# A graph network's row gathers: the padding rows of the edge table are not fetched, and the gather loops are cut differently

### What does this kernel compute?

```python
def _gcn_layer(x, W, b, edge_weight, edge_src, edge_dst):
    support = x @ W
    msgs = support[edge_src] * edge_weight[:, None]
    agg = jax.ops.segment_sum(msgs, edge_dst, num_segments=N_NODES)
    return agg + b
h = jax.nn.elu(_gcn_layer(layernorm(x), W1, b1, edge_weight, src, dst))
h = jax.nn.elu(_gcn_layer(h, W2, b2, edge_weight, src, dst))
x = x + h
# then, on xf = layernorm(x):
H = gelu(xf @ W1 + b1);  probs = softmax(H @ Wg + bg);  e = argmax(probs)
x = x + probs[e] * (H @ Wd[e] + bd[e])
```

### Which lines change?

For the first half of each layer the number of gathers per group is cut to those that hold real edges: FIRST_GATHERS is [1, 3, 4, 4] in place of four each, so four gathers fewer in a layer of 1,568. The group of padding alone keeps one. The parts of the slots left unfetched are set to zero once, on GpSimd, before anything else uses them. All waits on the counts of slots 0 and 1 are lowered by what was left out (48 and 16). GpSimd's loops, formerly two iterations (four halves) a round with the odd halves behind the loop, now do the first two halves of a layer as straight code and then four halves a round: 3 rounds and 20 rounds in layer 0 (before: 4 and 19), 24 in layer 1 (before: 24).

```diff
+    FIRST_GATHERS = [max(1, -(-(E - (NG - 1 - u) * GE) // P)) if E < (NG - u) * GE else T for u in range(HALF)]
+    FEWER = [T - n for n in FIRST_GATHERS] + [0] * HALF
...
-        NCONST = 10
+        NCONST = 10 + sum(n > 0 for n in FEWER)
...
+            for u in range(HALF):
+                if FEWER[u]:
+                    pool.memset(rows[:, u, FIRST_GATHERS[u]:T, :], 0.0).then_inc(s_const, 1)
...
-            def gathers(layer, source, i, par, half):
+            def gathers(layer, source, h, quarter, first=False):
+
+                half = quarter % 2
                 for u in range(HALF):
                     s = half * HALF + u
                     if u == 0:
-                        hold(pool, s_idx[layer], 2 * i + half + 1)
-                    hold(pool, s_mm[layer], SLOTS * i + s + 1)
-                    for t in range(T):
-                        at = idx[:, 2 * par + half, u, t:t + 1]
+                        hold(pool, s_idx[layer], h + 1)
+                    hold(pool, s_mm[layer], HALF * h + u + 1)
+                    for t in range(FIRST_GATHERS[u] if first else T):
+                        at = idx[:, quarter, u, t:t + 1]
                         pool.indirect_dma_start(rows[:, s, t, :], None, source,
                                                 bass.IndirectOffsetOnAxis(at, 0))\
                             .then_inc(s_gath[layer][s], 16)
...
+            def halves(layer, source, low, high):
+                for h in range(low, high):
+                    gathers(layer, source, h, h % 4)
+
+            def rounds(layer, source, low, high):
+
+                with pool.Fori(low // 4, high // 4) as r:
+                    for n in range(4):
+                        gathers(layer, source, 4 * r + (low % 4 + n), (low + n) % 4)
+
+            RAWH = 2 * RAWI + 1
+            LOOPS = (RAWH - 2) // 4 * 4 + 2
             pool.wait_ge(s_tcopied, 3 * GCH)
-            with pool.Fori(0, RAWI // 2) as q:
-                for par in range(2):
-                    iteration(0, x, 2 * q + par, par)
-            gathers(0, x, RAWI, RAWI % 2, 0)
+            gathers(0, x, 0, 0, first=True)
+            halves(0, x, 1, 2)
+            rounds(0, x, 2, LOOPS)
+            halves(0, x, LOOPS, RAWH)
             pool.wait_ge(s_xst, 16 * LNC + 1)
-            gathers(0, xn_d, RAWI, RAWI % 2, 1)
-            iteration(0, xn_d, RAWI + 1, (RAWI + 1) % 2)
-            with pool.Fori(RAWI // 2 + 1, ITERS // 2) as q:
-                for par in range(2):
-                    iteration(0, xn_d, 2 * q + par, par)
-            iteration(0, xn_d, ITERS - 1, (ITERS - 1) % 2)
+            halves(0, xn_d, RAWH, RAWH + 1)
+            rounds(0, xn_d, RAWH + 1, NH)
 
             pool.wait_ge(s_h1st, 16 * NB)
-            with pool.Fori(0, ITERS // 2) as q:
-                for par in range(2):
-                    iteration(1, h1_d, 2 * q + par, par)
-            iteration(1, h1_d, ITERS - 1, (ITERS - 1) % 2)
+            gathers(1, h1_d, 0, 0, first=True)
+            halves(1, h1_d, 1, 2)
+            rounds(1, h1_d, 2, NH)
...
-                    dve.wait_ge(s_gath[0][s + n], value)
+                    dve.wait_ge(s_gath[0][s + n], value - 16 * FEWER[s + n])
...
-                        dve.wait_ge(s_gath[0][s], 16 * T * ITERS)
+                        dve.wait_ge(s_gath[0][s], 16 * (T * ITERS - FEWER[s]))
...
-                    pe.wait_ge(s_gath[layer][half * HALF + u], 16 * T * (i + 1))
+                    pe.wait_ge(s_gath[layer][half * HALF + u], (i + 1) * (16 * T) - 16 * FEWER[half * HALF + u])
```

More of the change, by code:

```diff
@@ L95, in bass_gnn_then_routed_ffn @@
     assert NB == LNC * LNT and LNC == 2 * (RAWI - 1) and RAWI % 2 == 0 and LNC == 14 and NT % RING == 1 and NH < P
-    assert ITERS % 2 == 1 and ITERS > RAWI + 2
+    assert ITERS % 2 == 1 and ITERS > RAWI + 2 and RAWI % 4 == 0 and E > (NG - SLOTS) * GE
     xn_d = nc.dram_tensor("xn_scratch", [N, C], f32, kind="Internal").ap()
@@ L540, in gathers @@
                             .then_inc(s_gath[layer][s], 16)
-            def iteration(layer, source, i, par):
-                for half in range(2):
-                    gathers(layer, source, i, par, half)
+            def halves(layer, source, low, high):
[7 more added lines that the diff above has]
+            LOOPS = (RAWH - 2) // 4 * 4 + 2
             pool.wait_ge(s_tcopied, 3 * GCH)
-            with pool.Fori(0, RAWI // 2) as q:
-                for par in range(2):
-                    iteration(0, x, 2 * q + par, par)
-            gathers(0, x, RAWI, RAWI % 2, 0)
+            gathers(0, x, 0, 0, first=True)
+            halves(0, x, 1, 2)
+            rounds(0, x, 2, LOOPS)
+            halves(0, x, LOOPS, RAWH)
             pool.wait_ge(s_xst, 16 * LNC + 1)
-            gathers(0, xn_d, RAWI, RAWI % 2, 1)
-            iteration(0, xn_d, RAWI + 1, (RAWI + 1) % 2)
-            with pool.Fori(RAWI // 2 + 1, ITERS // 2) as q:
-                for par in range(2):
-                    iteration(0, xn_d, 2 * q + par, par)
-            iteration(0, xn_d, ITERS - 1, (ITERS - 1) % 2)
+            halves(0, xn_d, RAWH, RAWH + 1)
+            rounds(0, xn_d, RAWH + 1, NH)
             pool.wait_ge(s_h1st, 16 * NB)
-            with pool.Fori(0, ITERS // 2) as q:
-                for par in range(2):
-                    iteration(1, h1_d, 2 * q + par, par)
-            iteration(1, h1_d, ITERS - 1, (ITERS - 1) % 2)
+            gathers(1, h1_d, 0, 0, first=True)
+            halves(1, h1_d, 1, 2)
+            rounds(1, h1_d, 2, NH)
             pool.wait_ge(s_payst, 16 * NB)
```

### What did one profiled run look like?

One profiled execution on the slowest core, in us unless ns is written; L12 is line 12 of the kernel. 1 busy time (PEld: TensorE's weight loads), 2 busy tenths in 40 slices (PEclk: granted clock), 3 DMA queues, 4 the chain that ended last, 5 costly groups with the idle time before them and its releaser, 6 DMA issues.

```text
span 4601.4 us, 85184 instructions
## 1 busy us (share of the span) xinstructions
PE 3503.2 (76%) x21451; PEld 3293.4 (72%) x21452; DVE 2046.0 (44%) x7189; ACT 1224.6 (27%) x2040; POOL 3291.7 (72%) x3470
## 2 busy tenths in 40 slices
PE   4556767677666777668888888878878888769998
PEld 4555666666666666658787878878878787758887
DVE  6766433333333333334545454544444454453333
ACT  5554111000000000004433333333333333241111
POOL 6766777777777777767777777777777777616665
PEclk7667776666666666658888898888898888889999
DMA  5554443333333333334444444444444444345554
GB/s 162 180 175 127 119 119 115 113 111 113 112 113 113 112 112 113 112 95 129 149 144 143 146 147 145 142 147 144 143 145 146 145 143 146 120 140 178 177 177 149
DMA packets 248436, 628.04 MB, mean 136 GB/s; under 512 B 66407, under 2 KB 113142, under 8 KB 247742
## 3 DMA queue, kind: packets, MB, share of 16 engines
q0 software_dynamic: 174048, 492.93, 37.0%
q1 hardware_dynamic: 69646, 103.75, 6.3%
q10 hardware_dynamic: 4176, 26.61, 1.6%
HBM read 520.27 MB, written 103.73 MB: 136 GB/s over the span
## 4 chain that ended last, share of the span: by engine, by line
POOL 57%; issue 22%; PE 10%; DVE 6%; DMA 2%; POOLq 1%; ACT 1%; DVEq 1%; ACTq 0%; SPq 0%
POOL rows L538 54%; PE pA L1457 4%; PE pA L1316 3%; DVE LG L969 2%; DVE S L909 1%; POOL aggT L572 1%; POOL gates L577 1%; DMA rows<-h_scratch,idx 1%; DMA rows<-xn_scratch,idx 1%; PE pB L1357 1%; DVE LG L989 1%; POOL out_dram L582 1%; POOLq L358 1%; PE pC L1339 1%; PE pC L1447 0%
## 5 line engine op out<-in xcount | busy, mean ns | idle before, releaser
L1316 PE MATMUL pA<-S,rows 128*128 128x96 f32 x12544 | 2100.7, 341 | 1000.6 <-DMA rows<-xn_scratch,idx 399.2
L1316 PEld LDWEIGHTS pA<-S,rows 128*128 128x128 f32 x12544 | 1995.4, 252 | 1113.6 <-issue 388.4
L538 POOL DMA_INDIRECT rows<-h_scratch,idx x1568 | 1492.9, 952 | 495.1 <-issue 488.1
L538 POOL DMA_INDIRECT rows<-xn_scratch,idx x1296 | 1228.4, 948 | 397.7 <-issue 391.0
L909 DVE TENSOR_SCALAR S<-iota_p,tdst,twgt 128x96 f32<-128x96 f32 x3168 | 866.5, 349 | 1.5 <-issue 1.2
L960 DVE TENSOR_TENSOR aggT<-aggT,pA 128x192 f32 x784 | 274.9, 351 | 1052.8 <-PE pA L1316 869.0
L1009 DVE TENSOR_TENSOR zb<-pZ,brow 128x256 f32<-128x256 f32 x198 | 84.1, 425 | 850.4 <-issue 563.5
L1357 PE MATMUL pB<-work,w 128*128 128x128 f32 x3232 | 385.6, 278 | 0.0
L628 ACT ACTIVATE stage<-aggT 128x256 f32 x196 | 81.7, 417 | 1133.5 <-DVE aggT L960 1042.5
L1457 PE MATMUL pA<-aggT,work 128*128 x1680 | 382.3, 381 | 0.0
L1357 PEld LDWEIGHTS pB<-work,w 128*128 128x128 f32 x3232 | 369.0, 192 | 0.0
(11 more groups left out here) (188 smaller groups left out, 2556.6 us busy)
## 6 DMA issues: line engine op xcount, KB each, us to landing
pay_scratch<-work SPq DMA_DIRECT2D x98, 512.0 KB
rows<-h_scratch,idx POOLq DMA_INDIRECT x1568
rows<-xn_scratch,idx POOLq DMA_INDIRECT x1296
work<-in_x_dram ACTq DMA_DIRECT2D x15, 896.0 KB
xn_scratch<-work ACTq DMA_DIRECT2D x14, 896.0 KB, 4.0
h_scratch<-work SPq DMA_DIRECT2D x98, 128.0 KB
pay_scratch<-work SPq DMA_DIRECT2D x98, 128.0 KB
work<-in_x_dram SPq DMA_DIRECT2D x97, 128.0 KB
```

The lines of the kernel that those rows point to most:

```text
L538: pool.indirect_dma_start(rows[:, s, t, :], None, source, bass.IndirectOffsetOnAxis(at, 0))\
L1316: last = mm(to[:, k * W:(k + 1) * W], rows[:, slot, t, k * P:(k + 1) * P], Sx[:, t, :], start=(t == 0), stop=(t == T - 1))
```

### How long did it take before?

| | us |
|---|---|
| median of 3 runs (4600.81 to 4608.95) | 4603.02 |
| the profiled execution | 4603.17 |
| its span | 4601.4 |

### What was predicted before the run?

GpSimd's issue of gathers was taken to bind layer 1, VectorE and ScalarE to pace layer 0's raw halves. From 4603.0 us, minus 5.0 for layer 1 and 0 for the rest, it predicted 4598.0 us, range 4592.5 to 4603.

### What happened to the run time?

About level: a run takes 0.14% less time than it did.

| | before | after |
|---|---|---|
| median, us (22 runs each) | 4603.70 (4598.58 to 4610.25) | 4597.27 (4591.04 to 4602.59) |
| ratio, 95% interval | 1 | 0.9986 (0.9981 to 0.9992) |
| span of the profiled execution, us | 4601.4 | 4597.6 |

The kernel became 6.4 us faster (4603.70 - 4597.27). The interval stands for 3.7 to 8.7 us, so the change is clear of noise, and well inside 0.2% (9.2 us).

What follows compares the result with a forecast made beforehand.

Steps and rivals of the forecast that it cites:

- Layer 1: GpSimd's issue of gathers binds this layer; four gathers fewer at 1.257 us each save 5.0 us, wholly on the path.
- Layer 0: VectorE and ScalarE pace its raw halves; GpSimd's gain at the start returns as longer waiting for TensorE, so about 0.
- The two small terms: In layer 0, second half's first statistics come 0.5 us earlier; register steps lowering VectorE's waits take about as much.
- The new cut of the loops: GpSimd's loops keep as many rounds (23 and 24) and their edges cost nothing visible, so 0 us.
- The way to the other side: New indices or round edges open 0.44 us gaps at 47 rounds, 21 us more, giving 4619 us; chance of slower 0.06.

### Why was the prediction right, and where it missed?

**What made the kernel faster.** The main cause is four indirect gathers of padding rows fewer at the start of layer 1, where GpSimd's issue of gathers is the bound: 1.257 us each, 5.0 us in all. From the first to the last gather of that layer it was 1969.4 us before and 1964.4 after; the measured time fell by 6.4 us, from 4603.70 to 4597.27. With layer 0's gathers all kept and only layer 1's four left out, the kernel had the same ratio as the whole change (0.9986, interval 0.9977 to 0.9995). With twelve left out in layer 1, four of padding and eight of real edges, the median was 16.7 us lower than before and 15.4 us lower than with the new loops alone, where twelve gathers are 15.1 us.

**The number.** The forecast was 4598.0 us and 4597.27 was measured, 0.7 us off. The saving was off by twice that, 5.0 us forecast and 6.4 measured, because the median before, over 22 runs, came out 0.7 us above the 4603.0 that the forecast started from. That the time came out so near is in part luck.

**Layer 1, forecast at 5.0 us: right.** The forecast took the step from one gather to the next (0.95 us busy and 0.305 us between, over 1,567 steps without a visible wait) and called the saving wholly on the path, since TensorE's last product follows the last gather by 2.8 us. Both held; after the change that distance is 2.8 us again. That a single trace before and one after differ by just 5.0 us is less firm than it looks: with the new loops and all 1,568 gathers in layer 1, two traces show 1971.0 and 1971.3 us, 1.6 and 1.9 more than before, for a reason that no run shows. Against those, four gathers fewer brought 6.6 to 7.2 us of this stretch. By the measured times they brought 6.1 us (4601.02 us with the new loops alone, 4594.90 with layer 1's four left out as well). So the runs bear the 5.0 us out to about 2 us and no closer.

**Layer 0, forecast at about 0: right.** The forecast read it from two waits for TensorE, 4.93 us in the raw halves and 1.86 us behind them: an engine that waits there gives an earlier start back. After the change the raw halves' gathers, four fewer, had 5.8 us more idle time between them than before. With twelve gathers left out in layer 0 alone it was 12.9 us more, GpSimd waited 11.20 us for the first free slot, the raw halves took 365.5 us from VectorE's first statistics on (364.7 before), and the time did not move clear of the noise (ratio 0.9995, 0.9986 to 1.0005). The two small terms, 0.5 us gained by earlier statistics and as much lost to register steps on VectorE, were not measured apart; after the change the statistics of the second half still follow 1.78 us of idle VectorE and start 13.4 us after those of the first, as before, so the 0.5 us did not come.

**The new cut of the loops, forecast at 0: missed by 0.9 us.** The step that failed is "their edges cost nothing visible, so the new cut gives 0". It looked at the edges between rounds, which indeed show no gap in layer 1, and not at the entry of the loop, which in layer 1 stood right behind the wait for the last store of layer 0's output: 1.14 us from landing to first gather before, 0.26 after. With the new loops alone and every gather kept it was 0.26 too, and in the three other kernels with the new loops as well, so this belongs to the cut. Which part of it counts, the loop's entry or the waits with a value from its register, was not tried apart; and 0.9 us are read from the traces, as the time of the new loops alone (1.2 us lower by the medians) does not stand clear of the noise. In the new cut the loop of layer 1 is entered behind two straight halves, and no gap shows there. The sum 5.0 + 0.9 = 5.9 us leaves 0.5 us of the measured 6.4, and lies inside its interval of 3.7 to 8.7 us.

**The way to the other side did not come.** It was that new indices or round edges open gaps of 0.44 us at 47 places, 21 us in all. With the new loops alone the time was 0.9997 of that before (0.9988 to 1.0006), and in layer 1 no gather behind the first had more than 0.32 us of idle time before it, in any of the kernels. The 0.74 us from which the 0.44 was taken stood before the 114th gather of layer 0, which is inside a round of 64 and not at its edge.

### What carries over to other kernels?

The worth of work left out is read from the engine that binds in that stage: the same gathers were worth 1.257 us each where GpSimd issued without a wait, and nothing where it stood waiting for a slot. A loop's cost has two places, the edge between rounds and the entry. Here the edges of GpSimd's loops cost nothing that the traces show, and the entry with its waits on a register cost 0.9 us where it stood behind a wait that everything hung on: look there, and try straight code with constant wait values. Where the expected gain is near a thousandth of the time, three times the dose in one stage alone tells a cause in a few runs that the change itself would leave inside the scatter.

### What did the runs show of the hardware?

The raw halves are paced by more than work. Their round of two halves is 46 us, and in each VectorE stands about 8 us at the edge of its loop, with nothing that it waits for in the profile. The chain of waits of the kernel before at one such edge (L1115 is the loop, L1100 the branch behind it, L967 the first wait in the body):

```profile
103.01 0.06 DVEq L1115
103.07 4.53 issue
107.60 0.11 DVEq L1115
...
108.45 0.07 DVEq L1100
108.52 2.15 issue
110.67 0.06 DVEq L967
```

After the change the stand is there still. VectorE's timeline:

```profile
110.58 2.71 DVE L978 BATCH_NORM_STATS2 LG<-rows 128x6 f32<-128x256 f32 x8 [8.16 <-issue]
...
156.91 2.71 DVE L978 BATCH_NORM_STATS2 LG<-rows 128x6 f32<-128x256 f32 x8 [8.24 <-issue]
```

So the raw halves were told too simply as paced by the work of VectorE and ScalarE: some 8 of 46 us are this stand. It may be what keeps the gathers off the path there. An estimate from these rows: a round of two halves has 32 gathers, 40.2 us at 1.257, and VectorE's 46 us less 8 would be 38; without the stand GpSimd would be the slower of the two, and gathers left out would count. No run tried it. GpSimd's rounds of 64 gathers in layer 1 show no such gap: no idle time before a gather is longer than 0.32 us behind the first, edges included. The Trainium skill, in "Runtime: NRT & Kernel Launch", section "Instruction fetch mechanics", says that a taken branch to a target outside the instructions held at the moment makes the engine fetch them first and stall. The long stand on VectorE's loop and its absence on GpSimd's would fit that, but no run here shows that the 4.53 and 2.15 us are fetches; no body was shortened to try it.
